# A gated attention layer: score pairs that mix two kinds, fixed PSUM banks for the network, and one fixed round per step

### What is the reference?

```python
def layer(x):                                   # x (4, 2048, 256) f32
    xn = (x - mean(x)) / sqrt(var(x) + 1e-5)
    # 16 heads of 16; each query i attends to the keys j >= i of its batch
    q, k, v = heads(xn @ w_qkv + b_qkv)
    scores = einsum('bhid,bhjd->bhij', q, k) / sqrt(16)
    scores = where(j >= i, scores, -inf)
    s = einsum('bhij,bhjd->bhid', softmax(scores), v) -> (4, 2048, 256) @ w_out + b_out
    # network whose weights are +1/-1 (from booleans)
    h = concat([xn, -xn])                       # 512
    h = relu(s0 * h @ W0) * 2                   # 1024
    h = relu(s1 * h @ W1) * 2                   # 1024
    h = s2 * h @ W2                             # 256
    return x + s * h * sigmoid(h)
```

### Which lines change?

Score and maximum matmuls become single entries of the list, with one bank each. Plan now issues them two at a time as a mixed pair: one S, which ScalarE reads, on one half of the rows, and one M, which VectorE reads, on the other; pairs of one kind remain where only one kind is ready. The network keeps banks 0 and 1; S, M and the few other users share banks 2 to 6, where before every use took whichever of the seven came free first. Plan goes round a fixed cycle R R F R R V: two pairs, the network until it is no longer behind its pace, two pairs, then the products of one step, which are held until more than three steps wait. The unit in which network pairs are planned goes from 2 to 1, and some constants of Plan's clocks change.

```diff
     STREAM, STREAM_V = 2200.0, 2360.0
     PAIR = 0.1177
     ENTER = {"R": 0.2, "V": 0.11, "W": 0.2}
-    SEEN, FREED = 0.28, 0.18
-    EXP, MAX, MASKED_MAX = (1430.0, 0.119), (960.0, 0.065), (960.0, 0.2)
-    WAITING, LEFT = 4, 1
+    SEEN, FREED = 0.21, 0.27
+    EXP, MAX, MASKED_MAX = (1430.0, 0.119), (960.0, 0.065), (960.0, 0.085)
+    WAITING, LEFT = 4, 3
 
     SWAP = 0.45
 
-    SLACK, QUANTUM = 60, 2
+    SLACK, QUANTUM = 60, 1
+    ROUND = "RRFRRV"
+    EARLY = 2
 
     AHEAD = 2
...
+    def places(self, kind):
+        return range(F_BANKS) if kind == "f" else range(F_BANKS, BANKS)
+    def free(self, kind, count):
+        return sorted(self.release[n] for n in self.places(kind))[count - 1]
     def take(self, key, kind):
 
-        bank = min(range(BANKS), key=lambda n: self.release[n])
+        bank = min(self.places(kind), key=lambda n: self.release[n])
...
+    def whole(self, duration):
+        self.begun = max(self.begun, self.clock["PE"], *self.tile)
+        self.clock["PE"] = self.begun + duration
+        self.tile = [self.clock["PE"]] * HALVES
+    def on_tile(self, half, duration):
+        self.begun = max(self.begun, self.tile[half], self.clock["PE"])
+        self.tile[half] = self.begun + duration
+        self.clock["PE"] = max(self.begun, min(self.tile))
+        return self.tile[half]
...
     def take_scores(self):
-        t, pair = divmod(self.scores, 2)
+        t, h = divmod(self.scores, GH)
         g, s = divmod(t, STEPS)
         c, kb, cols, _, _ = self.steps[s]
-        at = self.emit("S", g, s, pair)
-        taken = [self.take((at, half), "exp") for half in range(HALVES)]
-        self.clock["PE"] += cols / self.STREAM
-        for bank in taken:
-            self.release[bank] = self.reads("ACT", self.clock["PE"], self.EXP, cols)
+        pair, half = divmod(h, HALVES)
+        at = self.emit("S", g, s, pair, half)
+        bank = self.take((at, 0), "exp")
+        done = self.on_tile(half, cols / self.STREAM)
+        self.release[bank] = self.reads("ACT", done, self.EXP, cols)
...
     def take_maxima(self):
-        n, u = divmod(self.maxima, len(self.units))
+        unit, second = divmod(self.maxima, HALVES)
+        n, u = divmod(unit, len(self.units))
         pair, ib, kc, k0 = self.units[u]
         cols = CHUNK - k0 % CHUNK
-        at = self.emit("M", n, u)
-        taken = [self.take((at, half), "ring") for half in range(HALVES)]
-        self.clock["PE"] += cols / self.STREAM
-        for bank in taken:
-            self.release[bank] = self.reads("DVE", self.clock["PE"], self.MASKED_MAX if kc == ib // TT else self.MAX, cols)
+        at = self.emit("M", n, u, 1 - second)
+        bank = self.take((at, 0), "ring")
+        done = self.on_tile(1 - second, cols / self.STREAM)
+        masked = kc == ib // TT
+        self.release[bank] = self.reads("DVE", done, self.MASKED_MAX if masked else self.MAX, cols) + 0.14 * masked
         self.maxima += 1
...
+    def rows_from(self, now):
+        scores, maxima = self.scores_from(), self.maxima_from()
+        at = self.free("ring", HALVES)
+        if self.scores % HALVES:
+            return "SM", at
+        if scores <= now and maxima <= now:
+            return "SM", at
+        if scores <= now:
+            return "SS", at
+        if maxima <= now:
+            return "MM", at
+        return None, max(min(scores, maxima), at)
     def choose(self):
         now = self.clock["PE"]
-        rows = min(self.scores_from(), self.maxima_from()) <= now
-        pair = sorted(self.release)[1]
+        rows, at = self.rows_from(now)
         behind = self.network_behind()
-        network = self.network_from() <= now and behind > -self.SLACK
+        network = self.network_from() <= now
         products = self.products_from() <= now
-        waiting = self.scores // 2 - self.products
-        if products and (waiting >= self.WAITING or self.mode == "V" and waiting > self.LEFT):
-            return "V"
-        if network and behind > 0:
+        waiting = self.scores // GH - self.products
+        last = self.scores == GH * TOTAL
+        for _ in self.ROUND:
+            turn = self.ROUND[self.turn % len(self.ROUND)]
+            if turn == "R" and rows:
+                if at <= now:
+                    self.turn += 1
+                    return rows
+                if network and behind > -self.SLACK:
+                    return "F"
+                if products and waiting >= self.EARLY:
+                    return "V"
+                return None
+            if turn == "F" and network and behind > 0:
+                return "F"
+            if turn == "V" and products and (waiting > self.LEFT or last):
+                self.turn += 1
+                return "V"
+            self.turn += 1
+        if network and behind > -self.SLACK:
             return "F"
-        if rows and pair <= now:
-            return "R"
-        if network:
-            return "F"
-        if products and not (rows and pair <= now + 0.3):
-            return "V"
-        return None
+        return "V" if products else None
...
-            if kind == "R":
-                scores = self.scores_from() <= self.clock["PE"]
-                if scores and self.maxima_from() <= self.clock["PE"]:
-                    ahead = max_step(self.maxima // 2) - self.scores // 2
-                    scores = ahead >= self.AHEAD or ahead > -2 and self.clock["ACT"] <= self.clock["DVE"]
-                if scores:
-                    self.take_scores()
-                else:
-                    self.take_maxima()
+            if kind in ("SM", "SS", "MM"):
+                mid = self.scores % HALVES
+                for what in ("MS" if kind == "SM" and mid else kind[::-1] if kind == "MM" else kind):
+                    if what == "S":
+                        self.take_scores()
+                    else:
+                        self.take_maxima()
...
             for place, (what, *arg) in enumerate(order):
                 if what == "S":
-                    g, s, pair = arg
+                    g, s, pair, half = arg
                     c, kb, cols, _, _ = steps[s]
-                    if pair == 0 and s == last_step[c] + 1 - TT * (CPB - c):
+                    if pair == 0 and half == 0 and s == last_step[c] + 1 - TT * (CPB - c):
 
                         pe.wait_ge(max_rows, (g * CPB + chunk_of(c) + 1) * ROWS * DMA)
-                    outs = [claimed((place, half)) for half in range(HALVES)]
-                    for half in range(HALVES):
-                        rows = slice(half * HALF, half * HALF + DEPTH_MAX)
-                        keys = kst[rows, k_slot(kb // TT, g % 2), pair, kb % TT * P:(kb % TT + 1) * P]
-                        pe.matmul(outs[half][:, 0:cols], keys, qst[rows, c, pair, 0:cols],
-                                  start=True, stop=True).then_inc(s_ready, 1)
+                    dst = claimed((place, 0))
+                    rows = slice(half * HALF, half * HALF + DEPTH_MAX)
+                    keys = kst[rows, k_slot(kb // TT, g % 2), pair, kb % TT * P:(kb % TT + 1) * P]
+                    pe.matmul(dst[:, 0:cols], keys, qst[rows, c, pair, 0:cols], start=True, stop=True).then_inc(s_ready, 1)
                 elif what == "M":
-                    g, at = arg
+                    g, at, half = arg
                     pair, ib, kc, k0 = units[at]
                     c, i, k1 = ib // TT, ib % TT, k0 % CHUNK
-                    if at == 0 or units[at - 1][1:3] != (ib, kc):
+                    if half == 1 and (at == 0 or units[at - 1][1:3] != (ib, kc)):
                         pe.wait_ge(q_loaded[c], (g + 1) * HALVES * PARTS * DMA)
                         pe.wait_ge(k_loaded[kc], (g + 1) * HALVES * PARTS * DMA)
-                    outs = [claimed((place, j))[:, 0:CHUNK - k1] for j in range(HALVES)]
-                    for j in range(HALVES):
-                        rows = slice(j * HALF, j * HALF + DEPTH)
-                        pe.matmul(outs[j], qst[rows, c, pair, i * P:(i + 1) * P],
-                                  kst[rows, k_slot(kc, g % 2), pair, k1:CHUNK], start=True, stop=True
-                                  ).then_inc(ring_ready, 1)
+                    dst = claimed((place, 0))
+                    rows = slice(half * HALF, half * HALF + DEPTH)
+                    pe.matmul(dst[:, 0:CHUNK - k1], qst[rows, c, pair, i * P:(i + 1) * P],
+                              kst[rows, k_slot(kc, g % 2), pair, k1:CHUNK], start=True, stop=True).then_inc(ring_ready, 1)
...
-                    for half in range(HALVES):
-                        h = pair * HALVES + half
-                        if h == 0 and g * STEPS + s == 0:
-                            act.wait_ge(kept.stored, 1)
-                        if h == 0 and g * STEPS + s >= P_SLOTS:
-                            act.wait_ge(pv_done, g * STEPS + s - P_SLOTS + 1)
-                        act.wait_ge(s_ready, g * SCORES + s * GH + h + 1)
```

(107 more changed lines are left out.)

### What does the profiler show before the change?

The page is one execution under the profiler, slowest core; times in us unless marked ns, Lnnn a source line. Parts: engine busy times, 40 slices in busy tenths (PEclk is TensorE's granted clock), DMA queues, the critical chain, the costliest instruction groups (busy, mean ns, idle before and its releaser), DMA issues.

```text
span 2387.5 us, 63409 instructions
## 1 busy us (share of the span) xinstructions
PE 2277.2 (95%) x23760; PEld 1558.8 (65%) x23760; DVE 1796.4 (75%) x4516; ACT 1541.1 (65%) x3199; POOL 913.9 (38%) x1080
## 2 busy tenths in 40 slices
PE   7998999999999999999999999999999999999985
PEld 6887666666666666666666666666666666666652
DVE  7766778777778777777877778787877777877732
ACT  5662666766667666666667666666666666676652
POOL 1004424342334435343443544253434434344433
PEclk9999999999999999999999999999999999999997
DMA  8983102121111213121211212131212112122222
GB/s 302 363 322 127 46 20 55 32 55 38 40 42 50 74 52 86 31 82 51 73 57 46 84 47 79 45 93 39 76 49 83 50 46 83 49 80 74 73 82 63
DMA packets 157854, 193.46 MB, mean 81 GB/s; under 512 B 65277, under 2 KB 102077, under 8 KB 157561
## 3 DMA queue, kind: packets, MB, share of 16 engines
q1 hardware_dynamic: 156600, 189.41, 26.2%
q10 hardware_dynamic: 960, 0.00, 0.0%
HBM read 112.13 MB, written 76.14 MB: 79 GB/s over the span
## 4 chain that ended last, share of the span: by engine, by line
PE 83%; DVE 5%; ACT 3%; DMA 3%; issue 3%; POOL 2%; SPq 1%; POOLq 0%; ACTq 0%; DVEq 0%
PE b_ps L1358 25%; PE b_pv_ps L1324 20%; PE b_ps L1292 13%; PE b_ps L1304 13%; PE b_ps L1354 5%; PE b_ps L1379 3%; DMA a_xs<-L_attn_x 2%; ACT b_probs L1414 2%; DVE b_part_max L1472 2%; PE a_qk_ps L291 2%; DVE b_ps L1469 1%; POOL b_u_lo L1228 1%; ACT b_u L1445 1%; PE a_v_ps L301 1%; DVE a_qk_parts L435 1%
## 5 line engine op out<-in xcount | busy, mean ns | idle before, releaser
L1414 ACT ACTIVATE b_probs<-b_ps 128x512 f32<-128x512 f32 (+3 forms) x2560 | 1203.1, 539 | 630.2 <-PE b_ps L1292 622.1
L1472 DVE TENSOR_REDUCE b_part_max<-b_ps 128x1 f32<-128x512 f32 x1536 | 961.4, 682 | 255.4 <-PE b_ps L1304 247.2
L1469 DVE CUSTOM_DVE_ANT_0 b_ps<-b_ps,k_mask 128x512 f32<-128x512 f32 (+3 forms) x1024 | 476.9, 520 | 172.7 <-PE b_ps L1304 169.0
L1324 PE MATMUL b_pv_ps<-b_probs,k_vst 128*32 128x512 f32 (+3 forms) x5120 | 568.6, 540 | 1.3 <-POOL b_probs L1195 0.8
L1292 PE MATMUL b_ps<-k_qst,k_kst 50*128 50x512 f32 (+3 forms) x2560 | 528.0, 406 | 31.7 <-ACT b_probs L1414 9.2
L1358 PE MATMUL b_ps<-b_u_hi,k_w 64*128 64x256 f32 x4096 | 551.0, 283 | 3.4 <-POOL b_u_lo L1228 1.3
L1358 PE MATMUL b_ps<-b_u_lo,k_w 64*128 64x256 f32 x4096 | 539.0, 277 | 0.0
L1304 PE MATMUL b_ps<-k_kst,k_qst 48*128 48x512 f32 (+3 forms) x2560 | 513.8, 399 | 20.5 <-ACT b_probs L1414 8.7
L1358 PEld LDWEIGHTS b_ps<-b_u_hi,k_w 64*128 64x128 f32 x4096 | 429.7, 187 | 28.2 <-DVE b_part_max L1472 8.1
L1358 PEld LDWEIGHTS b_ps<-b_u_lo,k_w 64*128 64x128 f32 x4096 | 429.5, 187 | 13.7
L1292 PEld LDWEIGHTS b_ps<-k_qst,k_kst 50*128 50x128 f32 x2560 | 260.5, 186 | 241.2 <-ACT b_probs L1414 82.9
(11 more groups left out here) (105 smaller groups left out, 1905.3 us busy)
## 6 DMA issues: line engine op xcount, KB each, us to landing
qk_parts<-a_qk_parts SPq DMA_DIRECT2D x64, 512.0 KB, 3.8
k_kst<-qk_parts SPq DMA_DIRECT2D x384, 64.0 KB, 2.3
k_qst<-qk_parts SPq DMA_DIRECT2D x384, 64.0 KB, 2.2
a_xs<-L_attn_x SPq DMA_DIRECT2D x16, 512.0 KB, 5.9
xn_T<-a_xT SPq DMA_DIRECT2D x16, 512.0 KB, 5.2
v_plain<-a_v_out SPq DMA_DIRECT2D x16, 512.0 KB, 5.2
k_xf<-xn_T SPq DMA_DIRECT2D x32, 256.0 KB, 3.5
b_v_in<-v_plain SPq DMA_DIRECT2D x64, 128.0 KB, 2.6
```

Source lines behind the costliest of these rows:

```text
L1324: mm = pe.matmul(pv_ps[h * VW:(h + 1) * VW, 0:cols], vst[:, kb // TT, kb % TT, h, :], probs[:, s % P_SLOTS, h, 0:cols], start=start, stop= ...
L1414: act.activation(probs[:, s % P_SLOTS, h, 0:cols], ps[:, banks[place, half][0], 0:cols], ACT.Exp, scale=HD ** -0.5).then_inc(exp_done, 1)
L1469: dve.tensor_tensor_reduce(src, src, mask[:, 0:CHUNK - k0 % CHUNK], 1.0, -3.0e38, ALU.add, ALU.max, dst).then_inc(ring_read, 1)
L1472: dve.tensor_reduce(dst, src, AX_X, ALU.max).then_inc(ring_read, 1)
```

### How long did it take before?

| | |
|---|---|
| median of three runs | 2391.61 us (2390.63 to 2393.33) |
| the profiled execution: time, span | 2389.22 us, 2387.5 us |
| TensorE matmul busy | 2277.2 us (95%) |
| VectorE busy | 1796.4 us (75%) |
| ScalarE busy | 1541.1 us (65%) |
| GpSimd busy | 913.9 us (38%) |
| mean granted TensorE clock | 0.981 |

### Faster or slower?

Faster: a run takes 2.9% less time than it did.

| | before | after |
|---|---|---|
| median of four runs | 2391.12 us (2385.72 to 2393.33) | 2319.78 us (2317.55 to 2322.95) |
| ratio, with its 95% interval | | 0.9706 (0.9686 to 0.9726) |
| profiled execution: span | 2387.5 us | 2315.8 us |
| mean granted TensorE clock | 0.981 | 0.986 |

A forecast was written before the change was run, and what follows sets the result against it. The prediction took TensorE to bound the second part, with pairs waiting for banks: 2392 us, minus 130 us of waits, plus 40 us for unequal widths, about 2300 us; range 2205 to 2410 us.

The forecast's parts named there:

- TensorE sets the time: Second part, 300 to 2300 us: chain 33% network matmuls, 23.5% products with v, 30% S and M pairs.
- its pairs wait for banks: S and M pairs: each holds the chain 0.25 us, where a clean one would take about 0.20 us.
- both readers have idle time to give: Before their main groups, ScalarE idles 630 us and VectorE 255 us, waiting for TensorE.
- The waits saved: S and M pairs and their reads: mixed pairs take away half of 260 us, 130 us.
- the 260 us: Chain of the second part: 120 us of bank waits inside pairs plus 142 us standing as reads.
- unequal widths: Mixed pairs last as long as the wider matmul, about 494 columns instead of 435: 50 to 60 us, charged 40 us.
- 120 us of waits for banks: Inside the S and M pairs: about 0.05 us of bank wait for each of 2400 pairs.
- the one on the products: Products with v: already about once per step, so mode changes stay; nothing charged.
- The way to the other side: Five banks for S and M: half rounds wait 0.15 us longer, no gain, about 2440 us; slower given 0.22.

### Why was the prediction right, and which of its terms were not?

**The main cause.** The kernel got 71 us faster because one pair of row-tiled matmuls now fills one PSUM bank for ScalarE and one for VectorE, where before it filled two for the same engine, which read them one after the other. With mixed pairs put into the old kernel, with the new clocks of Plan (their constants, and one for each half of the rows) but banks and order left as they were, it took 2343.3 us instead of 2389 us, 46 us less. With the pairs of the new kernel made of one kind again, and nothing else changed, it took 2427.7 us instead of 2319.8 us, 108 us more. With fixed banks in both, the fixed round gave another 26 us to mixed pairs (2345.5 to 2319.8 us) and, together with the new clocks of Plan, 9 us to pairs of one kind (2436.3 to 2427.7 us), which stayed slower than before. A smaller part is the granted clock. In the stretch of the trace that holds the gain, TensorE's clock stood at its lower level, 1.2 GHz, for 41 us before and for 7 us after; at half speed that is 17 us, my estimate of the clock's part in the 70 us of that stretch.

**The direction and the size** were forecast well, the size partly by luck: 2300 us was said, with 2205 to 2410 us as the range, and 2319.8 us was measured; 91 us were to go, 71 us went, an estimated 17 us of them by the clock, which no term of the forecast held. The reasoning was that TensorE sets the time, that its pairs wait for banks, and that both readers have idle time to give. All three held in the main: ScalarE's idle time before its exponentials fell by 66 us, VectorE's before its maxima by 71 us, and reads with issue fell from 142 to 54 us of the chain, the path of waits that ended last. The Trainium skill agrees in kind: "TensorEngine Tiling (Array Packing)", section "Performance Considerations", says that tiling speeds up TensorE but not the emptying of PSUM, and advises to use both ScalarE and VectorE for it. Both engines were used before too; in the runs here it paid only where both served the same pair. A strict alternation of whole pairs took 2472.4 us.

**The waits saved** were put at 130 us, half of the 260 us that the chain seemed to hold, and 40 us were charged against them for unequal widths: 90 us net. From the start of each matmul to the start of the next, score and maximum matmuls took 711 us of the stretch before and 586 us after, and the network 714 and 748 us. Together that is 90 us less, the same net, but about 17 us of it are the clock's. The reading behind the 260 us was also too simple. The reads and issue gave 88 us of their 142 us in the chain, while the pairs kept 0.25 us each there, where the prediction had seen 120 us of waits for banks. Some of these 120 us had another cause: a pair of 512 columns right behind a block of products took 338 ns in the median, against 237 ns between network matmuls, before as after. With the 470 separate blocks of products of the kernel before, that is an estimated 47 us which mixed pairs could not save.

**Unequal widths** were charged with 40 us, since a mixed pair lasts as long as its wider matmul. This was over-sized. From the starts in the trace of the kernel after, I took a pair with the two network pairs behind it, and subtracted 236 ns for these two:

| columns of the pair | cost, median | by the wider matmul | by the mean of both |
|---|---|---|---|
| 512 and 512 (237 cases) | 239 ns | 239 ns | 239 ns |
| 384 and 512 (100) | 208 ns | 239 ns | 209 ns |
| 256 and 512 (63) | 211 ns | 239 ns | 179 ns |
| 128 and 512 (35) | 202 ns | 239 ns | 149 ns |

Unequal pairs cost less than their wider matmul: the half of the rows that is done early goes on with its network matmul, and makes up a part of the difference. The Trainium skill, "TensorEngine Tiling (Array Packing)", section "Tiling Modes", says that tiles operate independently. The table agrees in full at 384 and 512 columns and only in part at the larger differences. Weighted with how often each kind stands between network matmuls (157, 144 and 68 times), the excess over the mean is about 40% of what the rule of the wider one gives. The rule gives 58 us over the kernel, so some 25 us is my estimate where 40 us had been charged.

**The step that failed is the one on the products.** The forecast said that products already come about once per step, so that the changes between their use of TensorE (all rows) and that of the pairs (two halves) stay as many as they were, at no cost. They did not. The list of work before has 470 separate blocks of products and the list after has 621, since the round takes one step's products at a time where the old rule often took two or three together. What a block costs is read from the chain of the kernel without the round, where blocks of one, two and three steps of full width stand side by side (start us, us, what):

```profile
1202.70 0.99 PE b_pv_ps L1364 x8
...
1209.32 1.85 PE b_pv_ps L1364 x16
...
1231.33 2.71 PE b_pv_ps L1364 x24
```

A further step costs 0.86 us and the first 0.99 us, 0.13 us more. The work on either side pays too. In the kernel after, an equal pair of 512 columns behind products took 338 ns in the median (197 cases), and 236 ns between network matmuls. The last two network pairs ahead of products took 333 ns (38 cases), and 235 ns elsewhere. The whole shows it as well: two network pairs, one step of products and such an equal pair took 1666 ns in the median of 27 cases, where 236, 860 and 236 ns make 1332 ns. A block thus costs about 0.33 us beside its work, an estimate from these medians, and 151 more blocks about 50 us. Of these some 20 us show as products, which got 21 us longer from start to next start. The other 30 us lie in the pairs and the network, whose 90 us would have been more without them. The same page of the Trainium skill says in "Tiling Modes" that a change of the tiling mode drains TensorE. The times on both sides of a block agree with it in kind; that the drain is what they consist of was not tested.

So 90 us came in where 90 us were forecast, 21 us went back to the products where nothing was forecast, and all else took 5 us less; that is the 70 us of the stretch, within the 4 us by which the sum of before reaches beyond it.

**The way to the other side**, that the five banks left for the pairs make them wait so long that the kernel takes about 2440 us, did not happen here, but it exists: fixed banks alone took the old kernel, with its pairs of one kind, to 2436.3 us. With mixed pairs the same five banks made no measurable difference (2345.5 us against 2343.3 us with seven shared ones). Two effects may cancel in that. In the profiled executions the clock stood at its lower level for 51 us of the stretch with shared banks and for 13 us with fixed ones, which is worth 19 us at half speed, so at an equal clock the fixed banks would cost mixed pairs about 20 us. The same estimate for pairs of one kind gives 47 us and 19 us more, 66 us. The cost of the banks thus hangs on who empties them, which the prediction did not see: it took the two parts of the change as independent.

### What carries over to other kernels?

Where matmuls are issued in pairs and wait for the readers of their outputs, give the two outputs of a pair to two engines; neither of two orders of whole pairs did as well here. Try the parts of such a change together as well as alone: the fixed banks cost 47 us with pairs of one kind and nothing measurable with mixed ones. Look at the granted clock before two times are compared: a part that costs time by its waits can give it back by the clock. And count the changes into another tiling mode and out of it, not only the work inside: an estimated 0.33 us each, 621 times, is about 200 us of this kernel; whether longer blocks would give some of it back without starving the readers was not tried.

### What was not expected of the hardware?

With mixed pairs the two halves of the rows can run apart. In the stretch after, 433 of 2438 score matmuls start 0.06 to 0.13 us away from the nearest maximum matmul; in the stretch before, 20 of 2420 start so far from the nearest other score matmul. Around 1188 us the halves stay 0.12 us apart from one pair to the next. A narrow matmul on one half is followed by the next work while the wider one beside it still streams: a 384-column and a 512-column matmul side by side cost 208 ns, what their mean width would, and a 128-column one beside 512 columns 202 ns, well above it. And 128 columns on both halves cost 116 ns in the kernel before, nearly as much as the 126 ns of 256 columns, taken in the same way.

The granted clock differed a little between the profiled executions. For the same stretches of both kernels (columns: stretch and its length; busy us of TensorE, weight loads, VectorE, ScalarE and GpSimd; granted clock; share and rate of DMA), before and after:

```profile
300.00:2300.00 2000.00, 1951.10 (x21143) 1306.78 (x21141) 1555.91 (x3880) 1342.40 (x2828) 818.85 (x964) 0.99 0.21 59
```

```profile
300.00:2230.00 1930.00, 1912.22 (x21249) 1292.34 (x21247) 1579.43 (x3894) 1391.87 (x2848) 826.39 (x971) 1.00 0.22 61
```

The clock records of the two traces have 41.0 us at the lower level, 1.2 GHz, in this stretch before and 6.8 us after. At half speed that is 17 us more lost before, of the 72 us between the profiled spans. The columns that TensorE issued in these times bear it out: before they come to what it issued in 20 us of the rest of the stretch, and after to 3 us.

This difference stands in every execution and goes with the banks. The mean granted clock was 0.974 to 0.983 in all executions of the kernels with shared banks, and 0.982 to 0.989 in all with fixed ones. The two comparisons in which the banks alone differ both show it: 0.980 to 0.983 shared and 0.986 to 0.989 fixed with pairs of one kind, 0.974 to 0.979 and 0.982 to 0.984 with mixed pairs. In the profiled executions, the lower level held for 51 us of the stretch with mixed pairs and shared banks, and for 3 to 13 us with fixed banks. Why the banks move the clock stays open.
